# The second spline convolution as one gather of corner products per edge, on one core

**Profiler page.** How to read it: one execution, slowest core, us unless ns; L and a number is a source line. 1 busy time by engine, 2 the same in 40 slices (tenths; PEclk the granted TensorE clock), 3 DMA queues, 4 the chain that set the end, 5 groups by cost and what they waited for, 6 DMA issues and landing times. The chain is left out here.

```text
span 29579.9 us, 285625 instructions
## 1 busy us (share of the span) xinstructions
PE 12419.2 (42%) x59764; PEld 11685.7 (40%) x59765; DVE 13299.9 (45%) x32834; ACT 2026.8 (7%) x5211; POOL 19079.3 (65%) x18080
## 2 busy tenths in 40 slices
PE   0000034245455556653333333336558804444449
PEld 0000033145444446653333333335557804444449
DVE  6895067333356654442222222225665681113336
ACT  0000000000000000000000000001112200000000
POOL 0488777767777767747767767766772007777770
PEclk9999965555577755555555555555555555555555
DMA  0300030000011111110010010011112000001101
GB/s 18 118 1 1 2 118 3 3 28 26 26 44 47 47 38 37 37 21 13 12 13 13 13 14 13 13 11 24 27 26 26 24 4 14 14 14 25 25 23 38
DMA packets 872229, 749.28 MB, mean 25 GB/s; under 512 B 425175, under 2 KB 715141, under 8 KB 871035
## 3 DMA queue, kind: packets, MB, share of 16 engines
q0 software_dynamic: 577536, 309.86, 7.0%
q1 hardware_dynamic: 294633, 438.78, 4.8%
HBM read 359.83 MB, written 396.21 MB: 26 GB/s over the span
## 5 line engine op out<-in xcount | busy, mean ns | idle before, releaser
L1431 POOL DMA_INDIRECT cells<-toc_pay,toc_at x3328 | 3303.0, 992 | 3122.5 <-DVE toc_pay L1362 2067.8
L1616 POOL DMA_INDIRECT msgs<-msg_out,msg_at x3264 | 3547.5, 1087 | 1117.9 <-issue 1033.6
L312 POOL DMA_INDIRECT rec_s<-scats_rec,scats_at x1568 | 2142.5, 1366 | 496.7 <-issue 494.3
L1510 PE MATMUL msg_pp<-w,msg_hT 128*128 x6528 | 1825.7, 463 | 1394.4 <-DVE msg_o L1578 1099.8
L803 POOL DMA_INDIRECT att_rows<-table_fst,att_at x1664 | 1794.3, 1078 | 700.2 <-issue 506.6
L1510 PEld LDWEIGHTS msg_pp<-w,msg_hT 128*128 128x128 f32 x6528 | 1542.1, 296 | 1702.6 <-issue 1537.2
L389 POOL DMA_INDIRECT cheb02p_rows<-table,cheb02p_at x1664 | 1652.6, 993 | 801.6 <-issue 489.7
L389 POOL DMA_INDIRECT cheb01p_rows<-table,cheb01p_at x1664 | 1684.7, 1012 | 610.1 <-issue 505.6
L389 POOL DMA_INDIRECT cheb11p_rows<-table,cheb11p_at x1664 | 1621.3, 974 | 657.7 <-issue 483.2
L389 POOL DMA_INDIRECT cheb12p_rows<-table,cheb12p_at x1664 | 1656.8, 996 | 590.8 <-issue 492.7
L312 POOL DMA_INDIRECT rec_d<-scatd_rec,scatd_at x1568 | 1657.6, 1057 | 498.9 <-issue 498.0
(11 more groups left out here) (434 smaller groups left out, 29303.1 us busy)
## 6 DMA issues: line engine op xcount, KB each, us to landing
cells<-fill_fill SPq DMA_DIRECT2D x96, 578.0 KB
msg_pay<-cells SPq DMA_DIRECT2D x204, 272.0 KB, 2.8
msgs<-fill_fill SPq DMA_DIRECT2D x104, 512.0 KB
cells<-toc_pay,toc_at POOLq DMA_INDIRECT x3328, 2.2
cheb01p_msg_rows<-msgs SPq DMA_DIRECT2D x208, 256.0 KB
msgs<-msg_out,msg_at POOLq DMA_INDIRECT x3264
fse<-att_rows SPq DMA_DIRECT2D x208, 144.0 KB, 1.7
att_rows<-fse SPq DMA_DIRECT2D x208, 144.0 KB
```

The source lines that it names most:

```text
L312: pool.indirect_dma_start(table[:, :], bass.IndirectOffsetOnAxis(ap=at[b][:, c:c + 1], axis=0), rec[b][:, c, :], None, bounds_check=P * NC ...
L1431: pool.indirect_dma_start(table[:, :], bass.IndirectOffsetOnAxis(ap=at[b][:, c:c + 1], axis=0), pay[b][:, c, :], None, bounds_check=P * NC ...
L1510: last = nc.tensor.matmul(to, hT[b][:, c, :], win, start=True, stop=True)
L1616: pool.indirect_dma_start(msgs[:, :], bass.IndirectOffsetOnAxis(ap=at[b][:, c:c + 1], axis=0), out[b][:, c, :], None, bounds_check=P * NC - 1,
```

**Timings so far.**

| | before |
|---|---|
| median of 3 runs | 29575.54 us |
| profiled execution, span | 29579.9 us |
| PE busy | 12419.2 us (42%) |
| DVE busy | 13299.9 us (45%) |
| ACT busy | 2026.8 us (7%) |
| POOL busy | 19079.3 us (65%) |
| software DMA queue | 577536 packets, 309.86 MB, 7.0% |
| hardware DMA queue | 294633 packets, 438.78 MB, 4.8% |

**Computes.**

```python
def spline_basis(pseudo):                     # KS = 5, K = 125, S = 8 corners
    pos = pseudo * (KS - 1)
    i0 = jnp.clip(jnp.floor(pos), 0, KS - 2).astype(jnp.int32)
    frac = pos - i0
    ...                                       # basis [E, 8], idx [E, 8]

def spline_conv(x, row, col, basis, idx, W, b):
    z = jnp.einsum('ni,kio->nko', x, W).reshape(N * K, Fout)
    gathered = z[col[:, None] * K + idx]
    msg = jnp.einsum('es,eso->eo', basis, gathered)
    out = jax.ops.segment_sum(msg, row, num_segments=N)
    deg = jax.ops.segment_sum(jnp.ones_like(msg[:, 0]), row, num_segments=N)
    return out / jnp.maximum(deg, 1.0)[:, None] + b

row, col = src, dst
x = x + gat(relu(layernorm(x)) ...)           # the attention layer's output
h = relu(layernorm(x))
new_pseudo = jnp.clip(pseudo + t[col] - t[row], 0.0, 1.0)
basis2, idx2 = spline_basis(new_pseudo)
out = x + spline_conv(h, row, col, basis2, idx2, conv_w, conv_b)
```

**Patch.** The sort by cell, both scatters of records and the loads of messages of the second spline convolution go. Instead,

- `attention_scores` also keeps each edge's destination node, and `cell_records` makes of it and of the edge's cell the index of a row, which with the three fractions is a record of 4 words;
- in one block, without barriers inside, GpSimd scatters these records to source order (`scatter_cells`, 1664 indirect DMAs straight from the record tile) while the other engines do the attention sums, their end and the layer norm, and then `corner_table`: h times all 125 kernel matrices, 100 tiles x 5 slabs of 25 x 32 columns, copied from PSUM by VectorE and ScalarE into a ring of four and stored as a table of 12,500 x 2 x 75 x 32 floats (slab 2 is in both halves);
- `spline_sums` gathers in source order, for each of 1664 columns with one indirect DMA, 20 x 32 floats (2560 bytes) per edge, which hold its 8 corners; VectorE weighs them (16 multiplications of 128x128 per group, one reduction), and TensorE and VectorE add them up per source node.

The attention sums keep their work per group, but add in three tables where they had four. The fill of `cells2` and `msgs2` with zeros goes, and that of `cell_s` (3.4 MB) comes. The core of the diff (the re-indented `attention_sums`, `norm_relu`, `node_ids` and the one-hot, adding and TensorE parts of `spline_sums`, which are like those of `src_sums`, are left out):

```diff
@@ attention_scores: DVE, once per group of 8 slots
+                    nc.vector.tensor_copy(node[:, slots], px[b % 2][:, :, D + 3])
@@ new functions
+def corner_table(nc, g, ph, block, h, w, F, ring, normed, lent, to):
+    CUT = 13
+    SQ = KS * KS
+    QUAD = P // F
+    hT = [ph.sb(f"hT{b}", [P, LO]) for b in range(2)]
+    pt = ph.ps("pt", [P, LO])
+    widths = (CUT, SQ - CUT)
+    banks = [lent, [ph.ps(f"pz{k}", [LO, half * F])[:, :] for k, half in enumerate(widths)]]
+    pz = [[bank[:, 0:n * F].rearrange("p (c f) -> p c f", f=F) for bank, n in zip(pair, widths)] for pair in banks]
+    spans = ((0, CUT), (CUT, SQ))
+    turned, kept, made, dve_out, act_out = (ph.sem(s) for s in ("turned", "kept", "made", "dve_out", "act_out"))
+    stored = [ph.sem(f"stored{b}") for b in range(len(ring))]
+    dve_slabs = ((0, 0, 0), (2, 0, 2), (2, 1, 0))
+    act_slabs = ((1, 0, 1), (3, 1, 1), (4, 1, 2))
+    until = lambda slabs, a: sum(x[0] <= a for x in slabs)
+    @block.tensor
+    def _(pe):
+        pe.wait_ge(normed, 1)
+        for t in range(NT):
+            if t % QUAD == 0:
+                nc.tensor.transpose(pt[:, :], h[:, t * F:(t + QUAD) * F], g.ident[0:LO, 0:LO]).then_inc(turned, 1)
+                pe.wait_ge(kept, t // QUAD + 1)
+            rows = slice(t % QUAD * F, (t % QUAD + 1) * F)
+            for a in range(KS):
+                n = KS * t + a
+                if n >= 2:
+                    old_t, old_a = divmod(n - 2, KS)
+                    wait(pe, dve_out, 3 * old_t + until(dve_slabs, old_a))
+                    wait(pe, act_out, 3 * old_t + until(act_slabs, old_a))
+                for k, (lo, hi) in enumerate(spans):
+                    last = nc.tensor.matmul(banks[n % 2][k][:, 0:(hi - lo) * F],
+                                            hT[t // QUAD % 2][rows, :],
+                                            w[rows, (a * SQ + lo) * F:(a * SQ + hi) * F], start=True, stop=True)
+                last.then_inc(made, 1)
+    def slab(copy, engine, out, t, k, a, half, r, first):
+        at = 2 * t + half
+        if first:
+            wait(engine, stored[at % len(ring)], 32 * (at // len(ring)))
+        engine.wait_ge(made, KS * t + a + 1)
+        for i, (lo, hi) in enumerate(spans):
+            last = copy(ring[at % len(ring)][:, lo:hi, r, :], pz[(KS * t + a) % 2][i][:, :, :])
+        last.then_inc(out, 1)
+    @block.vector
+    def _(dve):
+        for t in range(NT):
+            for k, (a, half, r) in enumerate(dve_slabs):
+                slab(nc.vector.tensor_copy, dve, dve_out, t, k, a, half, r, k in (0, 2))
+    @block.scalar
+    def _(act):
+        for t in range(NT):
+            if t % QUAD == 0:
+                act.wait_ge(turned, t // QUAD + 1)
+                nc.scalar.copy(hT[t // QUAD % 2][:, :], pt[:, :]).then_inc(kept, 1)
+            for k, (a, half, r) in enumerate(act_slabs):
+                slab(nc.scalar.copy, act, act_out, t, k, a, half, r, k in (0, 1))
+    @block.sync
+    def _(sp):
+        full = P // 8 * 7
+        for at in range(2 * NT):
+            t, half = divmod(at, 2)
+            sp.wait_ge(dve_out, 3 * t + (3 if half else 2))
+            sp.wait_ge(act_out, 3 * t + (3 if half else 1))
+            for lo, hi in ((0, full), (full, LO)):
+                sp.dma_start(to[lo:hi, t, half, :],
+                             ring[at % len(ring)][lo:hi, :, :, :].rearrange("p c r f -> p (c r f)")
+                             ).then_inc(stored[at % len(ring)], 16)
+        for b in range(len(ring)):
+            sp.wait_ge(stored[b], 32 * (2 * NT // len(ring)))
+def cell_records(nc, g, ph, block, att, node, index, made):
+    pos, i0, frac = (ph.sb(n, [P, NC]) for n in ("pos", "i0", "frac"))
+    steps_s = ph.sem("steps")
+    @block.vector
+    def _(dve):
+        steps = Steps(dve, steps_s)
+        steps(nc.vector.tensor_scalar(node, node, 150.0, None, ALU.mult))
+        for d, scale in ((0, 1.0), (1, 15.0), (2, 3.0)):
+            steps(nc.vector.tensor_scalar(pos[:, :], att[:, :, d], float(KS - 1), None, ALU.mult))
+            cell_of(nc, steps, pos[:, :], i0[:, :], frac[:, :])
+            nc.vector.tensor_copy(att[:, :, d], frac[:, :])
+            steps(nc.vector.scalar_tensor_tensor(out=node, in0=i0[:, :], scalar=scale, in1=node,
+                                                 op0=ALU.mult, op1=ALU.add))
+            if d == 0:
+                steps(nc.vector.tensor_scalar(i0[:, :], i0[:, :], 2.0, 73.0, ALU.is_ge, ALU.mult))
+                steps(nc.vector.tensor_tensor(node, node, i0[:, :], ALU.add))
+        nc.vector.tensor_copy(index, node).then_inc(made, 1)
+def scatter_cells(nc, g, ph, block, rows, cells, table, made):
+    sent = ph.pool_dma_sem("sent")
+    @block.gpsimd
+    def _(pool):
+        pool.wait_ge(made, 1)
+        for j in range(NC):
+            pool.indirect_dma_start(table[:, :], bass.IndirectOffsetOnAxis(ap=rows(j), axis=0),
+                                    cells(j), None, bounds_check=P * NC - 1, oob_is_err=False).then_inc(sent, 16)
+        pool.wait_ge(sent, 16 * NC)
+def spline_sums(nc, g, name, corners, F, cells, slo, tmap, accs):
+    groups = NC // GRP
+    W = 20 * F
+    with Phase(nc, name) as ph:
+        rows = [ph.sb(f"rows{b}", [P, GRP, W + F]) for b in range(DEEP)]
+        prod = ph.sb("prod", [P, GRP, 8, F])
+        lot = [P, DEEP * GRP]
+        sides = ph.sb("sides", [P, DEEP * GRP, 3, 2])
+        pairs, weights = ph.sb("pairs", [P, DEEP * GRP, 2, 2]), ph.sb("weights", [P, DEEP * GRP, 2, 2, 2])
+        steps_w = ph.sem("steps_w")
+        msg = [ph.sb(f"msg{b}", [P, GRP, F]) for b in range(2)]
+        oh = [ph.sb(f"oh{b}", [P, GRP, LO]) for b in range(2)]
+        sums = [ph.ps(f"sums{b}", [LO, GRP, F]) for b in range(2)]
+        oh_ready, weighed, msg_ready, mm_done, added, steps_a = (
+            ph.sem(s) for s in ("oh_ready", "weighed", "msg_ready", "mm_done", "added", "steps_a"))
+        started = ph.sem("started")
+        got = [ph.pool_dma_sem(f"got{b}") for b in range(DEEP)]
         with nc.Block() as block:
+            @block.gpsimd
+            def _(pool):
+                for n in range(groups):
+                    b = n % DEEP
+                    if n >= DEEP:
+                        pool.wait_ge(weighed, GRP * (n - DEEP + 1))
+                        pool.sem_inc(started, 1)
+                    for c in range(GRP):
+                        j = n * GRP + c
+                        pool.indirect_dma_start(rows[b][:, c, 0:W], None, corners[:, :],
+                                                bass.IndirectOffsetOnAxis(ap=cells[:, j, 0:1].bitcast(I32), axis=0)
+                                                ).then_inc(got[b], 16)
             @block.vector
             def _(dve):
...
+                def weights_of(t):
+                    steps = Steps(dve, steps_w, 3 * t)
+                    frac = cells[:, bass.ds(DEEP * GRP * t, DEEP * GRP), 1:4]
+                    nc.vector.tensor_scalar(sides[:, :, :, 0], frac, -1.0, 1.0, ALU.mult, ALU.add)
+                    steps(nc.vector.tensor_copy(sides[:, :, :, 1], frac))
+                    for k in range(2):
+                        last = nc.vector.tensor_tensor(pairs[:, :, k, :], bc(sides[:, :, 2, k], 2, lot + [2]),
+                                                       sides[:, :, 0, :], ALU.mult)
+                    steps(last)
+                    for k in range(2):
+                        last = nc.vector.tensor_tensor(weights[:, :, k, :, :].rearrange("p j c s -> p j (c s)"),
+                                                       bc(sides[:, :, 1, k], 2, lot + [4]),
+                                                       pairs[:, :, :, :].rearrange("p j c s -> p j (c s)"),
+                                                       ALU.mult)
+                    steps(last)
+                    assert steps.n == 3
+                def weigh(t, b):
+                    n = DEEP * t + b
+                    dve.wait_ge(got[b], GRP * 16 * (t + 1))
+                    for c in range(GRP):
+                        corner = rows[b][:, c, :].rearrange("p (q f) -> p q f", f=F)
+                        for k in range(2):
+                            at = 15 * k
+                            pair = corner[:, at:at + 6, :].rearrange("p (c s) f -> p c s f", s=3)[:, :, 0:2, :]
+                            last = nc.vector.tensor_tensor(
+                                prod[:, c, 4 * k:4 * k + 4, :].rearrange("p (c s) f -> p c s f", s=2),
+                                pair, bc(weights[:, b * GRP + c, k, :, :], 3, [P, 2, 2, F]), ALU.mult)
+                        last.then_inc(weighed, 1)
                     wait(dve, mm_done, n - 1)
+                    dve.wait_ge(weighed, GRP * (n + 1))
+                    nc.vector.tensor_reduce(msg[b % 2][:, :, :], prod[:, :, :, :].rearrange("p c k f -> p c f k"),
+                                            AX, ALU.add).then_inc(msg_ready, 1)
```

(192 more changed lines are left out.)

166 lines of the change are left out of this document (107 added, 59 removed).

**Effect.** The edit saved 7.6% of the run time.

The kernel after takes 27343.67 us (median of 4 runs, 27332.8 to 27344.62) where the one before takes 29576.14 in the same comparison: a ratio of 0.9245, 95% interval 0.9234 to 0.9257, or 2,230 us less.

What follows compares the result with a forecast made beforehand. TensorE was to bound the new block (2,560 us) and VectorE the gather stage (2,500); with 180 for records, weight load and finish, 5,240 us replace 7,100, giving 27,700 us, range 27,300 to 28,250.

Steps and rivals of the forecast that it cites:

- this mechanism and its sign: Stages behind 22,480 us: scatters paced by GpSimd go, new ones hide; 5,240 us for 7,100; faster by over 0.2%: chance 0.95.
- The block of sums, norm and table: New block: attention sums 1,095 us, their end and norm 90, corner table 1,335, weight turns 40; put at 2,560 us.
- TensorE paces the table: Corner table: TensorE streams 500 slabs of 2.67 us, 1,335 us, with copies and stores hidden behind it.
- the scatters just hide: New block: GpSimd's 1664 scatters at 1.39 us need 2,310 us, inside the block's 2,560 us.
- The rate put in for the stores: Corner table: 240 MB of stores at a fill's 344 GB/s take 700 us, hidden behind TensorE.
- The gather stage: Source-order gathers and sums: GpSimd needs 2,310 us, VectorE 2,430 us; taken as 2,500 us.
- VectorE's 11.7 us per group is the pace: Gather stage: VectorE's work and waits of 11.7 us per group, times 208, give 2,430 us, above GpSimd's 2,310.
- sixteen products: Gather stage, VectorE per group: sixteen products of 128 columns take 4.6 us.
- the reduction was put at 2.3 us: Gather stage, VectorE per group: the reduction of 2,048 columns takes 2.3 us.
- The rival that 545 MB of random rows would come at a third of the fill's rate: Gather stage: 2,560-byte rows reach only 115 GB/s, gathers take 4,750 us, total 29,950 us; slower by over 0.2%: chance 0.04.
- The attention scores: Before the attention sums: forecast changed only stages behind 22,480 us, so this stage was left as it was.
- records, loads and the finish: Smaller parts around the new stages: records, weight load and finish add 180 us.

**Why the prediction was right, and where it missed.**

**The cause of the gain.** The kernel became 2,230 us shorter because a pass of 1664 indirect DMAs on GpSimd no longer stands in the chain. Before, two passes paced two stages (2,196 and 2,280 us). After, there are again two passes, and GpSimd is busy for as long as before (19,146 us, 19,079 before), but one runs beside the attention sums and the corner table, where TensorE is full and GpSimd had nothing to do. With these scatters put in a block of their own ahead of the sums, and nothing else changed, the kernel took 29521.74 us (one run) beside 29586.3 for the one before. The block had hardly been slowed by them (2,504 us with, 2,483 without). The ranking, the source sums and the smaller parts that went are paid for by the table's 1,288 us, the records, and a gather pass that is longer than the passes it replaces. They do not quite pay for themselves: of the 65 us that remained with the scatters put ahead, a copy that was added to the attention scores explains more than all (143 us in a kernel that had only that copy, below), so that the exchange as such cost some 80 us, an estimate from these two kernels. The prediction had this mechanism and its sign, and its range held the time, 44 us above its lower bound of 27,300.

**The block of sums, norm and table: 2,560 us forecast, 2,504 measured.** That TensorE paces the table, with the copies and the stores behind it, was right: with the operands in bf16 the table took 850 instead of 1,288 us. That the scatters just hide was right too: in that kernel the block ended with them, and only 180 us were won. The rate put in for the stores (344 GB/s, from a fill with zeros) was too high for stores beside scatters; at their limit they reached 274.

**The gather stage: 2,500 us forecast, 2,428 measured, for a wrong reason.** The step "VectorE's 11.7 us per group is the pace" failed. Two of its terms were off and happened to cancel: sixteen products were put at 4.6 us and took 3.3, since they overlap, and the reduction was put at 2.3 us and took 3.6. When the reduction was halved, which takes 1.7 us per group off VectorE, the kernel took 27407.15 us, not less but 63 us more than the 27343.67 with all of it, and VectorE only waited 451 us for rows instead of 45. When 128 bytes per edge were gathered instead of 2560, it took 27421.02 us. So neither VectorE's work as such nor the bytes are the pace, but GpSimd's starts, which the prediction had beside it with 2,310 us and which took 2,386. The rival that 545 MB of random rows would come at a third of the fill's rate found no support: they came at 230 GB/s.

**What VectorE does to the starts was left out.** An undisturbed start takes 0.95 us and 0.3 us of issue, 2,080 us for a pass. In the gather stage it took 1.13 us. With half the multiplications gone as well as half the reduction, it took 1.01 us instead of 1.165 with half the reduction alone, and the kernel 0.9165 of the one before instead of 0.9263. So the multiplications stretch the starts. The reduction doesn't: the 424 starts beside it alone took 0.95 us each. But the comparison that makes the one-hot matrix does, which also reads two operands from SBUF: with the reduction halved it met 186 of the starts where it had met 5, and added 121 us. The Trainium skill, page "SBUF — State Buffer", section "Who interferes with whom", says that an instruction of VectorE with both inputs in SBUF contends with GpSimd's reads, and that `tensor_reduce` never does on this chip. The trace agrees on the reduction. For the operations with both inputs in SBUF it agrees in part: of the 537 starts that overlapped with products about half, 262, took more than 1.05 us, up to 3.06, and the others were hardly longer than 0.95 us. What decides between them was not tried.

**The attention scores: taken as unchanged, 154 us shorter.** This is the largest single part of the 356 us by which the forecast was too high. The change adds a copy of 0.17 us per group to VectorE there, and the stage's gathers went from 2,302 to 2,148 us. The kernel before with that copy alone became 143 us shorter (ratio 0.9952, interval 0.9935 to 0.9969), so the copy does it and not the new places of the tensors. The likely way is that it shifts VectorE's large two-input operations against GpSimd's starts: the mean start fell from 1078 to 995 ns with the median at 952. Where it fell, the traces show: starts over 1.05 us that lay mostly beside VectorE's addition of 128x1000 were 161 in the kernel before and 32 in the one with the copy, with the additions themselves as long as before (1.21 and 1.23 us). That a shift in time brings this about was only argued; no run varied it alone.

The rest of the difference is small change: 72 us in the gather stage, of which 70 had been added by rounding up, 56 in the block, and some 50 in the records, loads and the finish, put at 180 us. These and the attention scores make 336 of the 356 us; the other 20 come from the attention sums, which were taken to begin at 22,480 us where the trace before has 22,439, less 20 us by which the sum of 27,720 was rounded down.

**What to carry to other kernels.**

Where an engine paces stage after stage with starts of a fixed cost, count its passes in the chain, not its busy time: the gain here came with busy time unchanged, by putting one pass beside a stage in which that engine was idle. Before trusting a sum for two engines that come out within 10% of each other, take work off each in turn, since agreement of the total says nothing on which of them is the pace. Where GpSimd's indirect DMAs were the pace here, what cost on VectorE was not its time but the operations with two inputs in SBUF that the starts ran into; so a change to VectorE's work is to be judged by where it moves them, and can come out longer for less work or shorter for more.

**What the runs showed that I had not expected.**

- The reduction over corners, whose elements lie 32 floats apart, is slow: 2,048 elements took 3,592 ns and 1,024 took 1,885, 1.67 ns per element, where element-wise operations run at 1.04 ns (425 ns for 256 columns, 1,225 for 1,024). Reductions over neighbouring elements in the kernel before took 420 ns for 256 elements and 685 for 512, also 1.04 ns. No run changed the layout alone.
- Sixteen multiplications of 128x128, 288 ns each, end within 3.32 us: back to back they cost 208 ns apiece.
- Taking work off VectorE can lengthen GpSimd's starts: 1130 ns with the full reduction, 1165 with half of it. VectorE then reaches its next operations at another moment, and the one-hot comparison meets starts that it had missed. With 128 bytes per row it was 1161 ns, there with as many long starts (257 for 265), but longer ones.
- Twenty times the bytes per gathered row (2560 for 128) left the time of a start alone: 0.95 us undisturbed in both.
